# Turning the value products of an attention layer round: probabilities stationary, values and a column of ones moving

**Trace summary.** The page is one execution under the profiler, slowest core; times in us unless marked ns, Lnnn a source line. Parts: engine busy times, 40 slices in busy tenths (PEclk is TensorE's granted clock), DMA queues, the critical chain, the costliest instruction groups (busy, mean ns, idle before and its releaser), DMA issues. The chain is left out here.

```text
span 2878.5 us, 61823 instructions; the slowest of 8 cores (2841.3 to 2878.5 us)
## 1 busy us (share of the span) xinstructions
PE 2395.2 (83%) x26049; PEld 1383.6 (48%) x26057; DVE 1269.7 (44%) x2392; ACT 1556.3 (54%) x1888; POOL 323.8 (11%) x485
## 2 busy tenths in 40 slices
PE   1558678999997999999998888599899999999920
PEld 1223233433333333233322222399899999899920
DVE  3635463645446334244321001565455554554523
ACT  0024245476772877878789999054344443443410
POOL 0201110210102011010110000111011110111012
PEclk9889889999999999999999999699999999999965
DMA  8885986667333453234347221489998998999557
GB/s 195 180 194 173 244 245 213 191 162 183 89 107 114 111 137 92 85 89 139 105 111 155 74 74 45 139 150 197 178 197 189 185 188 183 187 191 183 104 170 239
DMA packets 193536, 445.33 MB, mean 155 GB/s; under 512 B 33904, under 2 KB 44528, under 8 KB 191088
## 3 DMA queue, kind: packets, MB, share of 16 engines
q0 software_dynamic: 69568, 180.91, 33.3%
q1 hardware_dynamic: 123696, 260.47, 31.3%
HBM read 437.15 MB, written 130.02 MB: 197 GB/s over the span
## 5 line engine op out<-in xcount | busy, mean ns | idle before, releaser
L1077 ACT ACTIVATE prob<-ps 128x1024 bf16<-128x1024 f32 (+3 forms) x1280 | 1061.8, 900 | 293.9 <-PE ps L878 272.0
L878 PE MATMUL ps<-qsl,kseg 64*128 64x512 bf16 (+3 forms) x2560 | 388.3, 354 | 95.4 <-ACT prob L1077 50.8
L1106 ACT ACTIVATE hid<-ps 128x1024 bf16<-128x1024 f32 x256 | 262.0, 1023 | 280.1 <-PE ps L1005 280.1
L1340 DVE TENSOR_TENSOR hid<-hid,ps 128x1024 bf16<-128x1024 bf16 x256 | 312.7, 1221 | 202.1 <-ACT hid L1106 202.1
L897 PE MATMUL ps<-prob,vseg 128*64 128x512 bf16 (+3 forms) x2560 | 358.0, 360 | 3.8 <-DVE prob L1200 3.8
L1200 DVE TENSOR_TENSOR prob<-prob,mask_sb 128x256 bf16<-128x256 bf16 x512 | 141.0, 289 | 406.3 <-ACT prob L1077 403.2
L997 PE MATMUL ps<-xtm,ring 128*128 128x0 bf16 x4096 | 276.5, 221 | 21.8 <-DVE ytok L1330 17.7
L1005 PE MATMUL ps<-xtm,ring 128*128 128x0 bf16 x4096 | 277.8, 221 | 9.5 <-issue 9.5
L851 PE MATMUL ps<-wv_sb,xb 128*128 128x512 bf16 x1024 | 262.3, 390 | 20.7 <-DVE tmp L1175 12.5
L825 PE MATMUL ps<-xb,wk_sb 128*128 128x512 bf16 x1024 | 260.3, 391 | 14.9 <-DVE rot_sb L1184 9.0
L1019 PE MATMUL ps<-hid,ring 128*128 128x0 bf16 x4096 | 256.7, 222 | 19.0 <-DVE hid L1340 19.0
(11 more groups left out here) (134 smaller groups left out, 1892.1 us busy)
## 6 DMA issues: line engine op xcount, KB each, us to landing
ring<-wuvy POOLq DMA_DIRECT2D x192, 512.0 KB, 12.9
kseg<-k_scr SPq DMA_DIRECT2D x160, 256.0 KB, 3.1
vseg<-v_scr SPq DMA_DIRECT2D x160, 256.0 KB, 3.9
xs<-xr SPq DMA_DIRECT2D x64, 512.0 KB, 9.4
g_scr<-zero SPq DMA_DIRECT2D x32, 1024.0 KB, 7.7
xrow<-g_scr SPq DMA_DIRECT2D x128, 256.0 KB, 6.2
y_scr<-ytok SPq DMA_DIRECT2D x8, 4096.0 KB, 36.3
xb<-xt POOLq DMA_DIRECT2D x16, 1024.0 KB, 14.1
```

Source lines behind the costliest of these rows:

```text
L878: m = pe.matmul(pS[h][:, hd, cols(u)], kseg[64 * hd:64 * (hd + 1), s % NKV, k0:k0 + 128], qsl[64 * hd:64 * (hd + 1), P % NQS, cols(u)])
L1077: a.activation(out, pS[h][:, :, cols(u)], AF.Exp, scale=SCALE).then_inc(S["a_exp"], 1)
L1106: a.activation(hid[:, c, h, :, :], ps[2 * (v % 2)][:, :, :], AF.Silu).then_inc(S["a_si"], 1)
L1340: v.tensor_tensor(part, part, ps[2 * (u % 2) + 1][:, :, :], ALU.mult).then_inc(S["d_h"], 1)
```

**Starting point.**

| what | from the profile of core 2 |
|---|---|
| TensorE products busy | 2395.2 us, 83% of the span |
| TensorE weight loads busy | 1383.6 us, 48% |
| VectorE busy | 1269.7 us, 44% |
| ScalarE busy | 1556.3 us, 54% |
| exponentials (L1077), 1280 | 1061.8 us, 900 ns each |
| ln and exp of the denominators (L1083, L1086), 32 each | 19.5 and 20.2 us |
| copies of sums and denominators (L1208, L1209), 32 each | 22.1 and 21.8 us |
| the multiplication behind them (L1217), 32 | 22.1 us |
| record of a weight load of 128x128 (L840), 1024 | 98 ns each |
| 200 to 500 us: TensorE, ScalarE, VectorE busy | 242, 127, 154 us of 300 |
| 500 to 800 us | 284, 202, 151 us |
| 800 to 1100 us | 282, 197, 136 us |
| 1600 to 1830 us | 189, 193, 46 us of 230 |
| value products (L897) before 1100, to 1400, to 1830 us | 1156 from 200 us on, 536, 852 |

**Task.**

```python
# x: (2, 8192, 1024) float32; 16 heads of 64, 8 latent keys and values per head
x = x + attention(layernorm(x))      # rotary q and k, softmax over keys and latents, W_out
x = x + experts(layernorm(x))        # top 2 of 8 experts, hidden size 2048, silu(x W1) * (x W2) then W3

mask_real = tpos[None, :] < page_end[:, None]          # pages of 16
scores = einsum('bhtd,bhsd->bhts', q, k_full) * scale
attn = softmax(where(mask, scores, -inf), axis=-1)
out = einsum('bhts,bhsd->bhtd', attn, v_full)
out = out.transpose(0, 2, 1, 3).reshape(B, T, C) @ W_out
```

**Modification.** The value products are turned round. 128 queries' probabilities are stationary (a load of 128x128) and 65 columns move: the 64 channels of one head's values and a column of ones, so that the denominator is the 65th column of the same sum. A unit of full width then has 16 products in place of 4 for the values and 4 for the denominators. The values lie in memory with two columns of ones behind each head's 64 (66 per head). The results have the queries on the partitions: VectorE takes the reciprocal of 8 columns and multiplies straight out of PSUM into bf16, TensorE transposes the four blocks of 128 queries, and VectorE copies the transposed result. ScalarE's ln and exp for each head pair go. The durations in the list schedule are changed with it, so that the order of the work around changes too.

```diff
--- before.py
+++ after.py
@@ -212,11 +212,10 @@
             if kb == 16 * i + 14:
                 after.append((("E", NUMBER["lat", i, 4 * (p // 4), 0], 0), 120))
                 after += [(("LVE", 0), 0), (("LVE", 1), 0)]
-            put(("A", u), "PE", 100 + 1.25 * n, *after)
+            put(("A", u), "PE", 50 + 0.94 * n + (240 if kb == 16 * i + 14 else 0), *after)
             if kb == 16 * i + 14:
-                put(("AC", P), "DVE", 1300, (("A", u), 150))
-                fill("N", (P,), 260, ("NR", P), "ACT", 1250, (("AC", P), 100))
-                put(("NM", P), "DVE", 550, (("NR", P), 150))
+                put(("AC", P), "DVE", 950, (("A", u), 150))
+                fill("N", (P,), 250, ("NM", P), "DVE", 690, (("AC", P), 100))
 
     for b in range(NBLK):
         i, tb = divmod(b, 4)

...
@@ -310,7 +309,7 @@
             begun[x] = now
             ns = job[x][1]
             if e == "PE":
-                now_mode = x[0] if x[0] in "SA" else "F"
+                now_mode = "S" if x[0] == "S" else "F"
                 ns += 100 if now_mode != mode else 0
                 mode = now_mode
             if x in frees:

...
@@ -437,7 +436,7 @@
 
     k_scr = nc.dram_tensor("k_scr", [DM, T], BF16).ap()
     q_scr = nc.dram_tensor("q_scr", [DM, OWN], BF16).ap()
-    v_scr = nc.dram_tensor("v_scr", [NPAIR, 128, T], BF16).ap()
+    v_scr = nc.dram_tensor("v_scr", [NPAIR, 128, T // 128 * 132], BF16).ap()
     x2_scr = nc.dram_tensor("x2_scr", [OWN, DM], F32).ap()
     g_scr = nc.dram_tensor("g_scr", [NEXP * OWN, DM], BF16).ap()
     y_scr = nc.dram_tensor("y_scr", [NEXP * OWN, DM], BF16).ap()

...
@@ -509,7 +508,7 @@
     wq_sb = wx_sb
     wo_sb = sb("wo_sb", [128, NCH, DM], BF16)
     kseg = sb("kseg", [128, NKV, 1024], BF16)
-    vseg = sb("vseg", [128, NKV, 8, 128], BF16)
+    vseg = sb("vseg", [128, NKV, 8, 2, 66], BF16)
     xs0at = place[0]
     prob = sb("prob", [128, NPB, 2, 2, TT], BF16)
     xs0 = sb("xs0", [128, 2, DM], F32, at=xs0at)

...
@@ -517,13 +516,12 @@
     ctb = sb("ctb", [128, NXB, 2, TT], BF16)
     tmp = sb("tmp", [128, 4, TT], BF16)
     rot_sb = sb("rot_sb", [128, 2, 2, TT], BF16)
-    vsb = sb("vsb", [128, 2, 4, 4, 128], BF16)
+    vsb = sb("vsb", [128, 2, 4, 4, 2, 66], BF16)
     xs = sb("xs", [128, 2, DM], F32)
     qsl = sb("qsl", [128, NQS, TT], BF16)
     attnb = sb("attnb", [128, NAT, TT], BF16)
-    avf = sb("avf", [128, 2, TT], F32)
-    denb = sb("denb", [128, 2, TT], BF16)
-    inv = sb("inv", [128, 2, TT], F32)
+    atq = sb("atq", [128, 2, 4, 2, 64], BF16)
+    rec = sb("rec", [128, 2, 2, 4], F32)
     x2at = place[0]
     x2 = sb("x2", [128, 2, DM], F32)
     xn2 = sb("xn2", [128, 2, DM], BF16)

...
@@ -553,6 +551,11 @@
 
     def second(x):
         return (x[0] + "+", *x[1:]) if (x[0] + "+", *x[1:]) in nth else x
+
+    def sums(qt, hd):
+
+        at = 66 * (2 * (qt % 2) + hd)
+        return pA[:, qt // 2, at:at + 65]
 
     def cols(u):
         return slice(first_col(u), TT)

...
@@ -595,7 +598,7 @@
                     for n in (vst_n[2 * j, p // 4], vst_n[2 * j + 1, p // 4]):
                         sp.wait_ge(S[f"st_v{n % 2}"], 16 * (n // 2 + 1))
                     sp.dma_start(out=kseg[:, s % NKV, :], in_=k_scr[128 * p:128 * (p + 1), 1024 * j:1024 * (j + 1)]).then_inc(S[f"ld_kv{s % NKV}"], 16)
-                    sp.dma_start(out=vseg[:, s % NKV, :, :], in_=v_scr[p, :, 1024 * j:1024 * (j + 1)].rearrange("p (k c) -> p k c", c=128)).then_inc(S[f"ld_kv{s % NKV}"], 16)
+                    sp.dma_start(out=vseg[:, s % NKV, :, :, :].rearrange("p k h c -> p (k h c)"), in_=v_scr[p, :, 1056 * j:1056 * (j + 1)]).then_inc(S[f"ld_kv{s % NKV}"], 16)
                 elif kind == "QL":
                     P = x[1]
                     i, p = divmod(P, NPAIR)

...
@@ -655,7 +658,8 @@
         def _(g):
             g.memset(mean_b[:, :], 1.0 / DM).then_inc(S["g_ms"], 1)
             g.memset(lk_sb[:, :, :], 0.0).then_inc(S["g_ms"], 1)
-            g.memset(lv_sb[:, :, :], 0.0).then_inc(S["g_ms"], 1)
+            g.memset(lv_sb[:, :, :, :], 0.0)
+            g.memset(vsb[:, :, :, :, :, :].rearrange("p a r k h c -> p (a r k h) c")[:, :, 64:66], 1.0).then_inc(S["g_ms"], 1)
             g.memset(selsum[:, :], 0.0).then_inc(S["g_ms"], 1)
             g.memset(zero[:, :], 0.0).then_inc(S["g_ms"], 1)
 

...
@@ -712,8 +716,8 @@
                             g.wait_ge(S["a_v"], max(nth["VE", a, tb, hf] for tb in range(4)))
                         else:
                             g.wait_ge(S["d_v"], max(nth["VE", a, tb, hf] for tb in range(4)))
-                        g.dma_start(out=v_scr[4 * hf:4 * hf + 4, :, TT * a:TT * (a + 1)].rearrange("r p c -> p r c"),
-                                    in_=vsb[:, n % 2, :, :, :].rearrange("p r k c -> p r (k c)")).then_inc(S[f"st_v{n % 2}"], 16)
+                        g.dma_start(out=v_scr[4 * hf:4 * hf + 4, :, 528 * a:528 * (a + 1)].rearrange("r p c -> p r c"),
+                                    in_=vsb[:, n % 2, :, :, :, :].rearrange("p r k h c -> p r (k h c)")).then_inc(S[f"st_v{n % 2}"], 16)
                     elif kind == "SC":
                         b = x[1]
                         g.wait_ge(S["d_pos"], nth["PO", b])

...
@@ -769,7 +773,7 @@
                 elif kind == "VP":
                     pe.wait_ge(S["a_v" if key[0] < 8 else "d_v"], nth["VE", *key])
                 elif kind == "N":
-                    pe.wait_ge(S["a_inv"], nth["NR", *key])
+                    pe.wait_ge(S["d_nrm"], nth["NM", *key])
                 elif kind == "OP":
                     pe.wait_ge(S["d_o"], nth["OE", *key])
                 elif kind == "TR":

...
@@ -894,27 +898,22 @@
                         else:
                             pe.wait_ge(S["a_exp"], nth["E", u, h])
                         for hd in range(2):
-                            pe.matmul(pA[64 * hd:64 * (hd + 1), 0, cols(u)], vseg[:, s % NKV, (kb + h) % 8, 64 * hd:64 * (hd + 1)],
-                                      prob[:, slot, h, hd, cols(u)], start=kb + h == 0, stop=False, tile_position=(0, 64 * hd),
-                                      skip_group_check=True)
+                            for qt in range(first_col(u) // 128, 4):
+                                m = pe.matmul(sums(qt, hd), prob[:, slot, h, hd, 128 * qt:128 * (qt + 1)], vseg[:, s % NKV, (kb + h) % 8, hd, 0:65],
+                                              start=kb + h == 0 and hd == 0 and qt % 2 == 0, stop=False, skip_group_check=True)
                     if last:
                         for hd in range(2):
-                            pe.matmul(pA[64 * hd:64 * (hd + 1), 0, :], lv_sb[:, p, 64 * hd:64 * (hd + 1)], plat[:, (2 * i + p // 4) % 2, hd, :],
-                                      start=False, stop=True, tile_position=(0, 64 * hd), skip_group_check=True)
-                    for hd in range(2):
-                        for h in (0, 1):
-                            r = 2 * hd + h
-                            m = pe.matmul(pA[32 * r:32 * (r + 1), 1, cols(u)], ones_b[:, 0:32], prob[:, slot, h, hd, cols(u)],
-                                          start=kb == 0, stop=False, tile_position=(0, 32 * r), skip_group_check=True)
-                    if last:
-                        for hd in range(2):
-                            m = pe.matmul(pA[64 * hd:64 * hd + 32, 1, :], lat1[:, 32 * (p % 4):32 * (p % 4) + 32], plat[:, (2 * i + p // 4) % 2, hd, :],
-                                          start=False, stop=True, tile_position=(0, 64 * hd), skip_group_check=True)
+                            for qt in range(4):
+                                m = pe.matmul(sums(qt, hd), plat[:, (2 * i + p // 4) % 2, hd, 128 * qt:128 * (qt + 1)], lv_sb[:, p, hd, 0:65],
+                                              start=False, stop=True, skip_group_check=True)
                     m.then_inc(S["p_a"], 1)
                 elif kind == "N":
                     P = x[1]
                     pe.wait_ge(S["d_acc"], nth["AC", P])
-                    pe.matmul(fbank(x), sel_b, denb[:, P % 2, :]).then_inc(S["p_n"], 1)
+                    for qt in range(4):
+                        m = pe.transpose(fbank(x).bitcast(BF16)[:, 128 * qt:128 * (qt + 1)],
+                                         atq[:, P % 2, qt, :, :].rearrange("p h c -> p (h c)"), ident_b)
+                    m.then_inc(S["p_n"], 1)
                 elif kind in ("OP", "OP+"):
                     b, hf = x[1:]
                     i, tb = divmod(b, 4)

...
@@ -1060,7 +1059,7 @@
                     a.wait_ge(S["a_rate"], nth["RS", t])
                     if n >= 2:
                         a.wait_ge(S[f"st_v{n % 2}"], 16 * (n // 2))
-                    a.activation(vsb[:, n % 2, :, tb, :], fbank(("VP", t, tb, hf)).rearrange("p (r c) -> p r c", c=128), AF.Copy,
+                    a.activation(vsb[:, n % 2, :, tb, :, 0:64], fbank(("VP", t, tb, hf)).rearrange("p (r h c) -> p r h c", h=2, c=64), AF.Copy,
```

(41 more changed lines are left out.)

**After the run.** The edit saved 4.2% of the run time.

The changed kernel takes 2751.43 us (median), where the kernel before takes 2867.04 us (2867.95 with the run beside it): 116 us less by the medians. A program on 8 cores now and then runs with one die at a lower granted clock; such executions (2867.41 us is one of the changed kernel's) are in these medians but in no ratio and no other time of this text. The ratio is 0.9583 with a 95% interval of 0.9547 to 0.9618, or 120 us less.

A forecast was written before the change was run, and what follows sets the result against it. TensorE was taken to bound most of attention, with ScalarE taking over after the change. About 85 us up to 1100 us and 60 to 80 behind, less some waits, made about 140 us less: 2727 us, range 2680 to 2790.

The forecast's parts named there:

- 85 us ahead of 1100 us: Attention up to 1100 us: some 290 rounds of 0.8 width were to give about 85 us.
- 60 to 80 behind: Behind 1100 us: ScalarE's 600 us of work at some 92% busy need 650 us instead of 730, 60 to 80 less.
- something off for waits: Waits on transfers and VectorE at the start were to give back some of the saving; no size given.
- A load and product of 65 columns cost 27 to 32 ns: Value products: a load hides under the product before it, so sixteen pairs take 0.5 us a round in place of 0.88.
- The rival: loads not hidden, 98 ns a pair, 3150 us: Value products: loads do not hide, 1.6 us a round, kernel about 3150 us; chance of slower 0.07.
- 207 us of TensorE work go, and a round needs 2.0 us of TensorE: Attention: 0.38 us saved over rounds worth 544 of full width; a round then needs 2.0 us of TensorE, 2.05 of ScalarE.
- ScalarE takes over: Attention after the change: a round needs 2.05 us of ScalarE against 2.0 of TensorE, so ScalarE becomes the limit.
- 40 us leave ScalarE: Division of each head pair: two table functions, 1.25 us, 32 times, leave ScalarE, 40 us.
- Copying out and dividing cost VectorE about the same: Behind each head pair: copying the sums out and the new division cost VectorE about the same as before.
- The expert layers stay as they are: Expert layers, behind attention: no change in their time.

**Why the prediction was right in direction and range, and 24 us too low.**

The main cause of the measured 116 us is that the separate pass of products with stationary ones goes: its result comes as the 65th moving column. With those denominator products alone left out of the kernel before, the expert layers began 71 us earlier (1783 us for 1854, medians of the eight cores), and the whole took 2811 us where the kernel before took 2881 to 2887 us on that chip. The second cause is that the division leaves ScalarE: with it left out too they began at 1740 us, another 43 us. ScalarE's time alone makes 14 to 27 of these: with an unused ln and exp per head pair put back into the changed kernel the ratio to the kernel before rose from 0.9583 to 0.9632, 14 us, and in one execution, the slowest of four, the start moved from 1737 to 1764 us, 27 us. The rest of the 43 us (the product that spread the denominators, the copy of them, the longer way behind a head pair) was not taken apart. Turning the value products round, taken by itself, is worth 3 us (1740 to 1737), less than these runs resolve.

The forecast of 140 us less was added up from 85 us ahead of 1100 us, 60 to 80 behind, and something off for waits. On core 4 56 and 50 us arrived, 106 together; by the medians of the eight cores the start of the expert layers moved by 117 us. Both terms were too large, and what was taken off for waits covered only a part of that.

Point by point:

- *A load and product of 65 columns cost 27 to 32 ns, as the loads hide under the products.* Right for the stream itself: 31 ns, from sixteen records that span 0.66 us with one of 0.194. A round's value products took 0.50 us where values and denominators took 0.88, and 0.50 was forecast. In the Trainium skill, "TensorE: Matmul & The Clock Gate", section "Back-to-back issue gap", the isolated gap is put at N/2.4 + 2.5 ns, an estimate of 30 ns for 65 columns; the trace agrees with 31. The same section names about 81 ns for a pair with 128 columns in a sustained stream; this kernel's query projections come to 55 ns a pair (67.1 us busy for 64 groups of sixteen, less one record of 0.221 us each), and here the measurement decides.
- *The rival: loads not hidden, 98 ns a pair, 3150 us.* It fell: the records of loads still last 97 ns each (303.9 us busy for 8704), but they overlap with the products and with each other. The 3150 us were given without a sum; 544 rounds of full width at 1.57 us in place of 0.88 would add up to some 3240 us, an estimate, if none of it hid behind ScalarE.
- *207 us of TensorE work go, and a round needs 2.0 us of TensorE.* Too much: products are busy 179 us less ahead of the expert layers on core 4 (1575 before, 1396 after). Two costs that no row shown before the change has come back in. Before a score product the sixteen products take 0.58 us and not the 0.50 that they take before a projection (1105.00 to 1105.58 us below); what makes the 0.08 us is open. The old products left no such gap: before a score product the four with ones took 0.34 us in the kernel before with half of its exponentials, before a projection 0.33. And in every second round the four score products take 0.75 us in place of 0.54 (1114.29 to 1115.04 us), because the second half of them waits for ScalarE, whose exponential of the round before ended at 1114.66 us (PEld is the loading of weights):

```profile
1105.00 0.65 PE L902 MATMUL ps<-vseg,prob 128*128 128x65 bf16 x16
1105.58 0.61 PE L882 MATMUL ps<-qsl,kseg 64*128 64x512 bf16 x4
...
1112.29 0.61 PE L882 MATMUL ps<-qsl,kseg 64*128 64x512 bf16 x4
1112.83 0.66 PE L902 MATMUL ps<-vseg,prob 128*128 128x65 bf16 x16
1113.33 1.03 PE L829 MATMUL ps<-xb,wk_sb 128*128 128x512 bf16 x4
1114.29 0.82 PE L882 MATMUL ps<-qsl,kseg 64*128 64x512 bf16 x4
1115.04 0.66 PE L902 MATMUL ps<-vseg,prob 128*128 128x65 bf16 x16
```

```profile
1114.28 0.10 PEld L882 LDWEIGHTS ps<-qsl,kseg 64*128 64x128 bf16 x2 [0.42 <-issue]
1114.71 0.10 PEld L882 LDWEIGHTS ps<-qsl,kseg 64*128 64x128 bf16 x2 [0.33 <-ACT prob L1076]
```

  So rounds of 2.00 and 2.20 us follow each other (their score products begin at 1112.29, 1114.29 and 1116.49 us), 2.10 in the mean where 2.39 were needed before. The wait is hidden in the busy time, since the records of the products run on through it: TensorE counts as busy 283 of 294 us there (1045 to 1339 us).
- *Up to 1100 us the saving is 85 us.* This term was mis-sized: it came to 56 us. The 612 exponentials of key units that core 4 had begun by 1100 us before the change had begun by 1044 us after it. Only 8 us of this had arrived by the 152nd exponential (487 us before, 479 after): there TensorE is busy 324 of 500 us and the transfers' share is 0.80. All of the rounds up to 1100 us had been counted at their full TensorE price. By that count, as an estimate by the number of exponentials, some 21 of the 85 us belong to the first 500 us, of which 8 arrived, and 64 to the stretch from there to 1100 us, of which 48 did.

```profile
L1077 ACT ACTIVATE prob<-ps x612: 365/1018/1054, 175.9 to 1099.5; 128x1024 bf16<-128x1024 f32 x93, 128x768 bf16<-128x768 f32 x20, 128x512 bf16<-128x512 f32 x20, 128x256 bf16<-128x256 f32 x20
```

```profile
L1076 ACT ACTIVATE prob<-ps x612: 377/1017/1074, 179.6 to 1044.4; 128x1024 bf16<-128x1024 f32 x93, 128x768 bf16<-128x768 f32 x20, 128x512 bf16<-128x512 f32 x20, 128x256 bf16<-128x256 f32 x20
```

- *ScalarE takes over, and behind 1100 us its 600 us of work at 92% busy need 650 us in place of 730: 60 to 80 us.* That ScalarE limits the new kernel was right: with half of the exponentials left out of both kernels the start of the expert layers lay 163 us apart and not 117, so ScalarE holds back 46 us. But the term was mis-sized too: 50 us arrived (1843 less 1100 before, 1737 less 1044 after), 40 of them up to the 933rd exponential, with which the key projections end before the change (1460 us, 1364 after). ScalarE's share was right up to the last exponential: 574 of 614 us, 93%. Behind it follow 78 us in which ScalarE has 4 to 5 us of work, before and after the change. The 730 us reached to 1830 us on core 2, whose last exponential began at 1793, so a part of this end was in them, and it was shortened like the rest. Two exponentials had been put at 2.05 us a round, the sum of their records; their records overlap, and a round bound by ScalarE takes 1.84. It did so already before the change: behind the last projection ScalarE had been busy 297 of 304 us, so there was hardly any slack to take up:

```profile
1563.77 0.39 PE L878 MATMUL ps<-qsl,kseg 64*128 64x512 bf16 x2 [0.24 <-ACT prob L1077]
1564.09 0.62 PE L897 MATMUL ps<-prob,vseg 128*64 128x512 bf16 x4
1564.64 0.40 PE L907 MATMUL ps<-prob,cst_sb 128*32 128x512 bf16 x4
1564.97 0.39 PE L878 MATMUL ps<-qsl,kseg 64*128 64x512 bf16 x2
1565.61 0.39 PE L878 MATMUL ps<-qsl,kseg 64*128 64x512 bf16 x2 [0.24 <-ACT prob L1077]
```

```profile
1499.66 0.39 PE L882 MATMUL ps<-qsl,kseg 64*128 64x512 bf16 x2 [0.30 <-ACT prob L1076]
1499.98 0.66 PE L902 MATMUL ps<-vseg,prob 128*128 128x65 bf16 x16
1500.67 0.39 PE L882 MATMUL ps<-qsl,kseg 64*128 64x512 bf16 x2
1501.50 0.39 PE L882 MATMUL ps<-qsl,kseg 64*128 64x512 bf16 x2 [0.44 <-ACT prob L1076]
```

  This is TensorE's timeline in ScalarE's stretch on core 4, before and after. A round lasts 1.84 us in both (1563.77 to 1565.61, 1499.66 to 1501.50). The value products got shorter and the wait for the exponential grew from 0.24 to 0.44 us: what TensorE saves here arrives as nothing. The last 347 exponentials took 305 us before the change (1460 to 1765) and 295 after (1364 to 1659); five pairs of ln and exp, 1.25 us each, went out of that stretch, which would account for 6 of the 10 us (not tried by itself).
- *40 us leave ScalarE.* Right as work (ScalarE is busy 1165 us before and 1128 after ahead of the expert layers on core 4); 14 to 27 us of them count in time.
- *Copying out and dividing cost VectorE about the same.* Wrong by a little: 66 us before (22.1, 21.8 and 22.1) and 42 after (6.5, 22.1 and 13.4), on an engine that is not the limit.
- *The expert layers stay as they are.* Right: 1005 and 1014 us on core 4, 1008 and 994 on core 2.
- The forecast ignored the new order of work. That was harmless: with the old durations in the list schedule the changed kernel reached 0.959 of the kernel before, against 0.9583.

**What to carry to other kernels.**

A row sum over the contraction axis is nearly free where the result's columns move: put a column of ones beside the moving operand and drop the pass of its own (0.33 us of a 2.39 us round here), and the sums then lie on the partitions of what they divide, so that a reciprocal of 8 columns replaces table functions over 512. Before adding up a saving, cut the span at the points where the limiting engine changes: of the microseconds saved on TensorE some three quarters arrived from 500 to 1100 us, where it was full (an estimate, 48 of 64), about a third in the first 500 us (8 of 21) and none in the stretch where a round followed ScalarE. Look also for a wait inside the busy time: a second engine that is 87% busy (ScalarE, 257 of 294 us) already held up every second round. Take an engine's price from the distance of two starts in a stretch that it bounds, not from the length of its records.

**What the runs showed of the hardware.**

- Loads of 128 stationary columns do not limit a stream of products of 65 columns: pairs came every 31 ns for sixteen in a row, with the granted clock at 1.00, the 2.4 GHz level, from 1100 to 1659 us.
- After such a burst a score product with 64 stationary rows began 0.58 us behind the burst's start, a projection with 128 rows 0.50 us (1105.00 to 1105.58, 1108.62 to 1109.12). What makes the 0.08 us was not tried.
- ScalarE's exponentials over 128x1024 follow each other every 0.92 us when nothing holds them (half of a round of 1.84): seven span 6.56 us in the kernel before, and one lasts 1.06. Their records are longer than that distance and overlap, with a median of 1.02 us up to 1044 us in the changed kernel and of 1.24 us in its ScalarE stretch.

```profile
1562.66 6.56 ACT L1077 ACTIVATE prob<-ps 128x1024 bf16<-128x1024 f32 x7
```

- TensorE's granted clock was 1.00 in ScalarE's stretch before and after the change, although the products' busy share fell from 0.85 (260 of 304 us) to 0.75 (241 of 320). It was not so in every run: with the denominator products alone left out it was 0.96 there (258 of 350 us busy), with neither denominators nor division 0.97 (245 of 330), and with the ln and exp put back 0.96 (249 of 330).
